# Sandwich attention kernel: denominators, squares and copies reordered, and the last batch's denominators taken straight from the probabilities

### What is the reference?

```python
x = layernorm(tokens); x = rmsnorm(x, norm_w)
q, k, v = x @ Wq, x @ Wkv                   # 16, 8, 8 heads of 64
q, k = l2norm(q) * gain_q, l2norm(k) * gain_k
sim = tanh(q @ k.T / 50) * 50 / 8           # 50: soft clamp
attn = softmax(where(causal, -max, sim))
x1 = tokens + layernorm((attn @ v) @ Wout)
out = x1 + layernorm(real(ifft(fft(layernorm(x1)) @ w)) + bias)
```

### Which lines change?

In all slots that prepare a next batch, the denominators and the sums of squares come ahead of the last two score blocks, and, from batch 1 on, ScalarE copies the projected chunks ahead of the slot's first tanh. In the last batch the denominators are summed by TensorE from the probabilities themselves (`last_denominators`), VectorE's sums for them are left out, and the DMA queue handles the last denominators of the batch before ahead of the norms. At the start, squares of pairs 1 and 3 go from GpSimd to ScalarE, centering of the second batch from GpSimd to VectorE, and the second sum of squares behind the first two score blocks.

```diff
--- before.py
+++ after.py
@@ -49,7 +49,7 @@
     uses = [("xT", 0)]
     for i in range(PAIRS):
         uses += [("pj", 0, i, k) for k in range(3)] + [("first_ssq",)] * (i == 1) + [("ssq", 0, 0)] * (i == 2)
-    uses += [("v", 0, t) for t in range(T)] + [("ssq", 0, 1), ("xT", 1)]
+    uses += [("v", 0, t) for t in range(T)] + [("xT", 1), ("ssq", 0, 1)]
     for b in range(B):
         nb, prep = b + 1, b <= B - 2
         for i in range(PAIRS):
@@ -293,10 +293,11 @@
                 if post:
                     store_den(p, 2)
                     spread_den(p, 2)
-                store_norms(b, 1)
-                if post:
-                    spread_landed(p, 2)
-                spread_norms(b, 2)
+                if prep:
+                    store_norms(b, 1)
+                    if post:
+                        spread_landed(p, 2)
+                    spread_norms(b, 2)
                 if post:
                     load_residual(p)
                 if b <= B - 4:
@@ -305,6 +306,9 @@
                     store_den(p, 3)
                     spread_den(p, 3)
                     spread_landed(p, 3)
+                if not prep:
+                    store_norms(b, 1)
+                    spread_norms(b, 2)
                 spread_norms(b, 3)
                 store_den(b, 0)
                 spread_den(b, 0)
@@ -442,6 +446,23 @@
                                            stop=(t == T - 1))
                 mm.then_inc(written(*use)[0], 1)
 
+            def last_denominators(i):
+
+
+                q = UN * (B - 1) + G * i
+                use = ("den", B - 1, i)
+                wait(pe, mask_done, 4 * (q + G))
+                wait(pe, *vacant(*use))
+                for t in range(T):
+                    for j in range(t + 1):
+                        for g in range(G):
+                            for h in range(2):
+                                at = P_AT[j][h] + (t - j) * P
+                                rows = slice((2 * h + g) * TILE_C, (2 * h + g + 1) * TILE_C)
+                                mm = pe.matmul(bank_of(*use)[rows, 0:P], pick[:, t, :],
+                                               prob[(q + g) % P_BUFS][:, at:at + P], start=(t == 0), stop=(t == j == T - 1))
+                mm.then_inc(written(*use)[0], 1)
+
             def out_project(p):
                 pe.wait_ge(wo_ready, 1)
                 wait(pe, o_done, PAIRS * (p + 1))
@@ -541,6 +562,10 @@
 
 
                 p, nb = b - 1, b + 1
+                if b == 0 and i == 0:
+                    for k in range(2):
+                        pe.wait_ge(first_sq[k], 2)
+                    sum_squares(("ssq", 0, 1), (0, 1))
                 if prep:
                     project(nb, i)
                 if i == 0:
@@ -586,21 +611,21 @@
                     scores(b, i, 1, 0)
                     if prep:
                         values_of_pair(b, i, post)
+                        if i >= 1:
+                            denominators(b, i - 1)
+                        elif post:
+                            denominators(p, PAIRS - 1)
+                        if i % 2 == 1:
+                            wait(pe, sq_done, PAIRS * b + i + 1)
+                            sum_squares(("ssq", nb, i // 2), (0, 1))
                     elif i >= 1:
-                        denominators(b, i - 1)
+                        last_denominators(i - 1)
                     else:
                         denominators(p, PAIRS - 1)
                     scores(b, i, 1, 1)
                     scores(b, i, 1, 2)
                     if not prep:
                         values_of_pair(b, i, post)
-                    elif i >= 1:
-                        denominators(b, i - 1)
-                    elif post:
-                        denominators(p, PAIRS - 1)
-                    if prep and i % 2 == 1:
-                        wait(pe, sq_done, PAIRS * b + i + 1)
-                        sum_squares(("ssq", nb, i // 2), (0, 1))
 
             pe.wait_ge(s_const, 5)
             warm(WARM)
@@ -617,16 +642,13 @@
             sum_squares(("ssq", 0, 0), (1,))
             project(0, 3)
             project_values(0, range(T))
-            for i in range(2):
-                pe.wait_ge(first_sq[i], 2)
-            sum_squares(("ssq", 0, 1), (0, 1))
             token_transpose(1)
             batches(iteration)
             x1_transpose(B - 2)
             mixing(B - 2)
             last_warm(LAST_WARM)
             values(B - 1, UN - 2)
-            denominators(B - 1, PAIRS - 1)
+            last_denominators(PAIRS - 1)
             values(B - 1, UN - 1)
             for g in range(G):
                 last_fan(g)
@@ -710,12 +732,18 @@
                         exp(b, G * i - 1)
                     elif post:
                         exp(p, UN - 1)
-                    tanh(b, G * i, 0)
-                    if prep:
+                    if prep and b >= 1:
                         p_copy(nb, i, (0, 1))
-                    tanh(b, G * i, 1)
-                    if prep:
+                        tanh(b, G * i, 0)
                         p_copy(nb, i, (2,))
+                        tanh(b, G * i, 1)
+                    else:
+                        tanh(b, G * i, 0)
+                        if prep:
+                            p_copy(nb, i, (0, 1))
+                        tanh(b, G * i, 1)
+                        if prep:
+                            p_copy(nb, i, (2,))
                     if i == 0:
                         if late:
                             x1_copy(b - 2)
@@ -745,10 +773,21 @@
                     tanh(b, G * i + 1, 2)
 
             token_copy(0)
-            for i in range(PAIRS):
-                p_copy(0, i, range(3))
+            def first_squares(i):
+                for k in (1, 2):
+                    wait(act, *copied("pj", 0, i, k))
+                if i == 3:
+                    wait(act, *written("ssq", 0, 0))
+                act.activation(sq[1][:], raw[i][:], ACT.Square).then_inc(first_sq[1], 1)
+
+            p_copy(0, 0, range(3))
+            p_copy(0, 1, range(3))
+            first_squares(1)
+            p_copy(0, 2, range(3))
+            p_copy(0, 3, range(3))
             v_copy(0, range(T))
             token_copy(1)
+            first_squares(3)
             batches(iteration)
             exp(B - 1, UN - 1)
             x1_copy(B - 2)
@@ -845,18 +884,8 @@
                     if post and prep and i == 2:
                         rstd(1, p, EPS_LN)
 
-            def first_squares(i):
-                for k in (1, 2):
-                    wait(gp, *copied("pj", 0, i, k))
-                if i == 3:
-                    wait(gp, *written("ssq", 0, 0))
-                gp.tensor_tensor(sq[1][:], raw[i][:], raw[i][:], ALU.mult).then_inc(first_sq[1], 1)
-
             rstd(0, 0, EPS_RMS_LN)
-            first_squares(1)
             rstd(0, 1, EPS_RMS_LN)
-            center_tokens(1)
-            first_squares(3)
             batches(iteration)
             mask(B - 1, UN - 1)
             rstd(3, B - 2, EPS_LN)
@@ -867,10 +896,10 @@
 
         @block.vector
         def _(ve):
-            def center_first():
-                wait(ve, rs_done[0], 1)
-                for t in range(T):
-                    ve.tensor_scalar(xin[0][:, t, :], xin[0][:, t, :], ln[0][1][:, t, 0:1], ln[0][3][:, t:t + 1],
+            def center_first(m):
+                wait(ve, rs_done[0], m + 1)
+                for t in range(T):
+                    ve.tensor_scalar(xin[m][:, t, :], xin[m][:, t, :], ln[0][1][:, t, 0:1], ln[0][3][:, t:t + 1],
                                      ALU.subtract, ALU.mult).then_inc(x_centered, 1)
 
             def setup_weights():
@@ -1026,17 +1055,15 @@
                                    .rearrange("p t (h o) -> p t h o", o=1).broadcast_to([P, T, 2, DH]))\
                       .then_inc(fan_done, 1)
 
-            def weigh(b, i, groups=range(G)):
+            def weigh(b, i):
 
                 n = PAIRS * b + i
                 last = n == PAIRS * B - 1
                 wait(ve, o_done, n)
-                for g in groups:
+                for g in range(G):
                     wait(ve, av_done, G * n + g + 1)
                     wait(ve, *((last_spread, g + 1) if last else (spread_done[g], 32 * (n + 1))))
                     ve.tensor_tensor(og[g][:], acc[:, g, :], spread[:, g, :], ALU.mult).then_inc(og_done, 1)
-                if G - 1 not in groups:
-                    return
                 wait(ve, og_done, G * (n + 1))
                 if i == 0 and b >= 1:
                     wait(ve, *written("op", b - 1))
@@ -1125,7 +1152,8 @@
                         elif post:
                             weigh(p, i + 2)
                     if i >= 1:
-                        sums(b, G * i - 1)
+                        if prep:
+                            sums(b, G * i - 1)
                     elif post:
                         sums(p, UN - 1)
                     if not prep:
```

(10 more changed lines are left out.)

### What did one profiled run look like?

The page is one execution under the profiler, slowest core; times in us unless marked ns, Lnnn a source line. Parts: engine busy times, 40 slices in busy tenths (PEclk is TensorE's granted clock), DMA queues, the critical chain, the costliest instruction groups (busy, mean ns, idle before and its releaser), DMA issues.

```text
span 578.9 us, 12053 instructions
## 1 busy us (share of the span) xinstructions
PE 541.7 (94%) x4555; PEld 299.7 (52%) x4555; DVE 438.5 (76%) x1017; ACT 432.0 (75%) x448; POOL 198.6 (34%) x383
## 2 busy tenths in 40 slices
PE   6788999999999999999999999999999999949993
PEld 4343555456454655456455645455454655526462
DVE  4786657886786778768986778859885788839976
ACT  2359888887889788987888788986988877853820
POOL 2514422261422533343323524243222314321433
PEclk9899999999999999999999999999999999979997
DMA  5225133433435143533526233433425323143111
GB/s 168 57 67 129 46 97 96 117 97 81 96 102 133 46 96 105 116 92 96 115 78 151 47 91 92 116 95 97 102 61 134 78 75 105 37 118 96 65 55 37
DMA packets 36471, 53.28 MB, mean 92 GB/s; under 512 B 4277, under 2 KB 23998, under 8 KB 36414
## 3 DMA queue, kind: packets, MB, share of 16 engines
q1 hardware_dynamic: 36414, 52.52, 36.0%
HBM read 47.26 MB, written 5.24 MB: 91 GB/s over the span
## 4 chain that ended last, share of the span: by engine, by line
PE 56%; DVE 18%; ACT 7%; issue 6%; DMA 3%; POOL 2%; SPq 1%; POOLq 0%; DVEq 0%; ACTq 0%
PE acc L420 24%; PE score L402 13%; PE bank L363 5%; PE bank L451 4%; PE bank L441 4%; ACT prob L697 3%; PE bank L371 3%; ACT prob L703 2%; DVE p_sum L1007 2%; DVE ln L935 2%; DVE p_sum L1010 2%; DVE xres L1055 2%; DVE og L1037 2%; PE bank L379 1%; DVE ysq L978 1%
## 5 line engine op out<-in xcount | busy, mean ns | idle before, releaser
L821 POOL TENSOR_SCALAR_AFFINE_SELECT prob<-prob 128x256 f32<-128x256 f32 x256 | 121.1, 506 | 276.0 <-ACT prob L703 276.0
L697 ACT ACTIVATE prob<-score 128x768 f32<-128x768 f32 (+1 forms) x192 | 163.0, 882 | 62.6 <-PE score L402 61.7
L402 PE MATMUL score<-raw 64*128 64x512 f32 (+3 forms) x1024 | 166.0, 453 | 2.6 <-ACT prob L697 2.6
L420 PE MATMUL acc<-prob,vs 128*64 128x512 f32 (+3 forms) x1024 | 146.5, 439 | 8.6 <-DVE og L1037 8.1
L703 ACT ACTIVATE prob<-prob 128x2560 f32<-128x2560 f32 x64 | 150.0, 2344 | 1.0
L420 PEld LDWEIGHTS acc<-prob,vs 128*64 128x64 f32 x1024 | 68.8, 138 | 100.7 <-issue 63.9
L402 PEld LDWEIGHTS score<-raw 64*128 64x128 f32 x1024 | 86.6, 188 | 48.5 <-issue 32.0
L363 PE MATMUL bank<-xT,w_c 128*128 128x512 f32 x192 | 98.0, 632 | 4.7 <-DVE ssg L954 2.9
L1018 DVE RECIPROCAL rden<-bank 128x128 f32<-128x128 f32 x32 | 30.6, 956 | 63.6 <-PE bank L441 63.6
L652 ACT COPY raw<-bank 128x512 f32<-128x512 f32 x96 | 56.1, 585 | 23.7 <-PE bank L363 23.6
L1037 DVE TENSOR_TENSOR og<-acc,spread 128x512 f32<-128x512 f32 x64 | 42.3, 685 | 36.0 <-DMA spread<-den_rows 34.5
(11 more groups left out here) (115 smaller groups left out, 468.2 us busy)
## 6 DMA issues: line engine op xcount, KB each, us to landing
scale<-rn_rows SPq DMA_DIRECT2D x64, 384.0 KB, 5.1
spread<-den_rows SPq DMA_DIRECT2D x124, 128.0 KB, 3.2
xin<-in_L_attn_tokens_dram SPq DMA_DIRECT2D x8, 256.0 KB, 5.5
xres<-in_L_attn_tokens_dram SPq DMA_DIRECT2D x8, 256.0 KB, 5.4
den_rows<-rden SPq DMA_DIRECT2D x31, 64.0 KB, 1.5
out_dram<-res SPq DMA_DIRECT2D x7, 256.0 KB, 5.3
rn_rows<-rn SPq DMA_DIRECT2D x17, 64.0 KB
prob<-in_L_attn_Wkv_dram SPq DMA_DIRECT2D x2, 256.0 KB, 3.9
```

The source lines that it names most:

```text
L402: mm = pe.matmul(s[:, h, at:at + N - j * P], kq[rows, 0, j * P:(j + 1) * P], kq[rows, 1 + g, j * P:N], start=True, stop=True)
L420: mm = pe.matmul(acc[h * DH:(h + 1) * DH, g, j * P:N], vs[j][b % V_BUFS][:, head * DH:(head + 1) * DH], prob[q % P_BUFS][:, P_AT[j][h]:P_A ...
L697: act.activation(prob[q % P_BUFS][:, at:at + 2 * w].rearrange("p (g n) -> p g n", g=2), score[(UNITS * k + u) % 2][:, :, 0:w], ACT.Tanh).t ...
L821: gp.affine_select(out=blk, in_=blk, compare_op=ALU.is_ge, fill=0.0, base=0, pattern=[[0, 2], [1, P]], channel_multiplier=-1).then_inc(mas ...
```

### How long did it take before?

| | |
|---|---|
| median of 3 runs | 583.01 us (581.13 to 584.76) |
| the profiled execution, its own time | 580.59 us |
| its span in the profile | 578.9 us |
| TensorE busy | 541.7 us, 94% |
| VectorE busy | 438.5 us, 76% |
| ScalarE busy | 432.0 us, 75% |
| GpSimd busy | 198.6 us, 34% |
| mean granted TensorE clock | 0.981 |
| chain that ended last | TensorE 56%, VectorE 18%, ScalarE 7%, issue 6%, DMA 3% |

### Did it help?

The kernel now needs 1.6% more time.

The changed kernel takes 592.55 us (median of 4 runs, 591.87 to 594.64) against 582.24 us beside it: ratio 1.0158, 95% interval 1.0117 to 1.0198. It is 10 us slower. Its profiled span is 591.3 us, against 578.9 us.

What follows compares the result with a forecast made beforehand. TensorE was taken to set the pace from 75 to 500 us, with the gain expected in the last batch. 583.0 - 4.8 (last batch) - 2.0 (start) + 1.0 (middle) = 577.2, stated as 577.5 us; range 571 to 584 us.

Steps and rivals of the forecast that it cites:

- I allow a loss of 1 us over all batches: Middle batches: with denominators ahead of the last two scores, the next slot's scores wait for tanh; 1 us lost in all.
- The strongest way to slower: Seven earlier batches: each of 28 slots stalls TensorE 0.5 us, 14 us lost against 7 won, 590 us; slower by over 1%: 0.10.
- At the start … 2 us of gain: Start: a sum of squares TensorE waited 2.1 us for moves behind the first scores; VectorE and GpSimd lose squares; 2 us gained.
- Net gain 4.8 us: Last batch: 11.5 us gained from removed waits and a faster clock, less 6.7 us for extra denominator matmuls in four pairs.
- Both waits: Last batch: TensorE's waits of 3.66 us for VectorE's sums and 4.64 us for the spread should go, 8.3 us.
- the 0.035 that I had scaled from 24 of them: Last batch: 24 records took 0.84 us, so 48 more records a pair cost 1.7 us, four pairs 6.7 us.

### Why was the prediction wrong?

I forecast a small gain, 577.5 us in a range of 571 to 584; the kernel became 10 us slower, by 1.2 to 2.0%, 592.55 us. The main cause: in the seven batches that prepare the next one, the denominators and sums of squares went ahead of a slot's last two score blocks. With that order alone put back the changed kernel took 583.15 us, level with the kernel before (0.9986 of it), and with ScalarE's chunk copies put back behind the tanh too, 578.70 (0.9904).

**The step that failed: "I allow a loss of 1 us over all batches" for the new order.** The trace shows 17.0 us lost by the start of the last batch, in steady batches 2.85 us each (68.86 against 66.01 us with both reorderings undone). Of this the new order alone, on top of the copies, made 10.2 us where I had allowed 1: the last batch started at 507.48 us with it and at 497.27 with the order put back. The mechanism was named in the prediction: the next slot's scores follow directly and must wait for the tanh that frees their buffer. Only its size was off, and it could have been read before. A score block waits for the tanh of the block two before it; the last two blocks took 1.57 us together, ScalarE began its two tanh 0.96 us after they began, and one tanh of that size takes about 0.8 us, so that the first buffer comes free some 0.2 us after TensorE is through; the next block began 0.35 us after. That is a certain stall and not a risk: 27 waits of 0.35 us are in the trace of the changed kernel, one for each slot that follows moved work, and in length the steady slots grew by 0.41 us each. The denominators and squares, 1.08 and 1.49 us of TensorE's work, had covered it. With the squares alone put back behind the last blocks, 12 of the 0.35 us waits went and the kernel took 587.38 us. The Trainium skill, page "PSUM — Partial Sum Buffer", section "Engine vs sequencer instructions", says that matmuls start and complete in program order; by that rule nothing behind a waiting score block can fill its gap, and the trace agrees: at one start of a slot the buffers of the first two projected chunks were free from 247.03 us on, TensorE waited until 247.85 for the score buffer, and the first projection came at 249.56, behind both score blocks.

**The copies ahead of the first tanh** had no term of their own in the sum. They cost and they help. With the order put back, the copies ahead cost 1.20 us a batch: in the first slot the third and fourth score blocks wait 0.17 and 0.36 us for tanh instructions that stand behind the copies, in the second a value projection and the mixing wait some 0.2 us each for copies. With the new order in place, to put the copies back cost a further 1% (598.68 us); the third projected chunk then waits 0.68 us for a copy behind exp and tanh, 24 times between 75 and 500 us. The new order lets TensorE reach the projections sooner against ScalarE's exp, which ends 2.9 us after the slot's first score block begins where it ended 1.0 to 2.3 us after it, and the copies ahead answer that. So the 2.85 us a batch are 1.20 for the copies and 1.65 for the order on top of them; the order without the copies costs 3.82.

**"The strongest way to slower", each slot stalls by 0.5 us on tanh or on a chunk copy, 590 us,** is what happened, at 0.71 us a slot. It was given a chance of 0.10 in all, because I looked at how little TensorE waited in the middle of the kernel before and took that for a limit on gain alone. Its waits from 75 to 500 us (us in total, times, longest):

```profile
PE acc L420 <- DVE og L1037: 3.1, 6, 0.9
PE bank L441 <- DVE p_sum L1012: 0.6, 1, 0.6
```

These 3.7 us hold no wait for a tanh at all: the gaps were covered by the order that the change gave up.

**"At the start … 2 us of gain" failed.** VectorE lost no squares there: GpSimd's two went to ScalarE, and VectorE took on the centering of the second batch. The first score block did start 4.2 us earlier, 31.03 instead of 35.20 us, but 2.2 us of that were the sum of squares, now behind it, and 1.0 us went to slower score blocks. With both reorderings of the middle undone, the last batch still started at 490.99 us, against 490.47 before: the start's gain was handed back within two slots. The three windows rows below are of the changed kernel, with busy us of PE, PEld, DVE, ACT, POOL, then the granted clock:

```profile
28.00:31.00 3.00, 0.19 (x2) 0.00 (x0) 3.00 (x4) 2.20 (x3) 0.00 (x0) 1.00 0.07 21
31.00:36.00 5.00, 4.97 (x57) 2.86 (x58) 0.68 (x2) 1.02 (x1) 0.00 (x0) 0.66 0.64 158
36.00:42.00 6.00, 6.00 (x32) 3.34 (x31) 5.49 (x20) 4.68 (x7) 0.00 (x0) 1.00 0.04 11
```

TensorE, out of work sooner, waited 2.83 us for normalized keys, was busy for 0.19 of 3 us, and then was granted 0.66 of its clock over 5 us, 0.50 (1.2 GHz) from 32 to 35 us: the first two blocks took 2.76 us instead of 1.77 and the sum of squares 2.16 instead of 1.52. By the next slot it was 1.1 us ahead, at the start of the second batch 1.1 us behind. With both reorderings undone the clock fell a second time, to 0.54 from 46 to 49 us behind a wait of 2.09 us. With VectorE's sums put back too, the same two waits were followed by no fall, and that trace has the last batch at 489.19 us, 1.3 us ahead of the kernel before. The score blocks behind the two waits, first with both undone, then with the sums back too:

```profile
31.46 2.27 PE L406 MATMUL score<-raw 64*128 64x512 f32 x8 [2.82 <-DVE raw L1017]
46.28 3.36 PE L406 MATMUL score<-raw 64*128 64x512 f32 x8 [2.09 <-ACT prob L719]
```

```profile
32.33 1.77 PE L406 MATMUL score<-raw 64*128 64x512 f32 x8 [2.83 <-DVE raw L1000]
45.53 1.77 PE L406 MATMUL score<-raw 64*128 64x512 f32 x8 [2.09 <-ACT prob L702]
```

So what the start is worth hangs on the clock, from a loss of 0.5 us to a gain of 1.3 in these traces; no kernel was run with the start alone changed.

**"Net gain 4.8 us" in the last batch** came true as a sum, 88.4 to 83.8 us, but not term by term, so that the match is in part luck. Both waits, 8.3 us together, went. What turned that into time was the queue order: with both reorderings of the middle undone and the norms' store put back ahead of the denominators' in the DMA queue, the gain vanished (583.19 us, 1.0003 of the kernel before), and one wait of 9.10 us stood in place of the two. New waits took a part: the norms, now sent later, hold the third slot, for 0.73 us in the changed kernel and 3.20 us with both reorderings undone; and in the changed kernel, with its new order ahead of the last batch, a score block of the first slot waits 1.53 us for a tanh, a wait that is gone with the order put back. The direct denominators cost 1.31 us a pair (2.39 us for 80 records against 1.08 for 32), 0.027 us a further record and not the 0.035 that I had scaled from 24 of them; but they gained nothing. With both reorderings undone, VectorE's sums put back and the queue order kept, the kernel took 573.76 us, 0.9848 of the kernel before, where it was 0.9904 with the direct denominators: 3 us faster by the ratios, and 2.8 us in the traces from the start of the last batch to the matmuls that fan out its last inverse denominators. The wait for those sums, 3.38 us, lay in the shadow of the wait for the norms but for 0.4 us.

### What carries over to other kernels?

An engine with no gaps can owe that to the work that stands between a producer and the one that reuses its buffer; before work is moved, compute how long the successor's buffer stays taken and what fills that time. Two moves that each look harmless can each shift the partner engine's order, so price them one by one, and in each other's presence. When a stall at the end of a kernel is removed by several edits at once, put each back alone: here a store moved in a DMA queue gave the whole gain of the last batch, and the costlier arithmetic beside it took some of it away. A gain of 1 or 2 us at the start of a kernel can be smaller than what the clock does there from one trace to the next.

### What did the runs show of the hardware?

- While GpSimd squared a 128x1536 tile (2.75 us), one 128x128 step of VectorE's inverse norms beside it took 2.72 us instead of 0.29, in the kernel before; beside the squaring before that, a step with one input took 2.26 us instead of 0.23:

```profile
16.03 2.75 POOL L853 TENSOR_TENSOR sq<-raw 128x1536 f32<-128x1536 f32 x1 [9.60 <-ACT raw L652]
...
16.60 2.26 DVE L971 TENSOR_SCALAR ssh<-ssg 128x128 f32<-128x128 f32 x1
...
28.42 2.75 POOL L853 TENSOR_TENSOR sq<-raw 128x1536 f32<-128x1536 f32 x1
...
28.60 2.72 DVE L982 SCALAR_TENSOR_TENSOR rn<-yxx,rn 128x128 f32<-128x128 f32 x1
```

  Both steps ended within 0.2 us of the squaring beside them. With the squares on ScalarE (1.49 us) no such step is long. The Trainium skill, "GPSIMD Engine Reference", section "Specifications", says that GpSimd contends with VectorE instructions that have two SBUF inputs, or run in a mode that uses two ports; the step of 2.72 us has two inputs, and the trace agrees. For the step with one input no run shows in which mode it ran. Beside GpSimd's centering of four 128x128 tiles (3.33 us from 25.12 us on) the steps with two inputs took 0.29 to 0.42 us, so not all of GpSimd's work holds them up.
- A set of 40 small matmuls into 32 columns each (80 records) took 2.39 us where the set of 32 records took 1.08 us: 0.027 us for each further record and, worked out from the two, an estimate of 0.2 us for the fixed part.
- The granted clock can fall where TensorE has been idle, and need not: at the start it was 0.66 over 5 us behind a wait of 2.83 us in the changed kernel, and stayed at 1.00 behind the same wait in two other traces with the same start; behind a wait of 2.09 us in the next slot it fell to 0.54 with both reorderings undone and stayed at 1.00 in the changed kernel.
